# Routing work of batch 0 placed at other steps of attention's last units

### What is the reference?

```python
h = _layernorm(x) * (1 + ca) + sa
x = x + ga * _L0_attn_ref(h, Wq, Wk, Wv)          # scores, softmax, values per head
h = _layernorm(x) * (1 + cb) + sb                  # "rows": normed, turned
# _L0_ffn_ref(h):
scores = sigmoid(h @ gate_w.T)                     # "logits", then scores
sfc = scores + gate_bias
# best 2 of 4 groups by the sum of their top 2, then the top 4 experts of those
topk_w = topk_w / (topk_w.sum(-1) + 1e-20)         # "combine" weights
y = einsum(silu(g) * u, down_proj, combine_w) + shared expert
x = x + gb * y
```

### What was edited?

The constants are set relative to `LAST_ROWS` for rows and logits: rows turned at 237 and 238 (with a wait for the last maxima), logits at 240 (matmuls at 239), weights turned at 251 and 253. VectorE does the norm whole at step 234, and cuts the weights from step 251, one part of the helper a step, the rest after the loop and ahead of the last `invert`. ScalarE's root stays at step 234.

```diff
--- before.py
+++ after.py
@@ -574,8 +574,8 @@
 
             READY = OUT - 1
             LAST_ROWS = max(k for k in range(ALL_STEPS) if asked_for(k))
-            NORMED, ROWS_TURNED, LOGITS, WEIGHTS_TURNED = LAST_ROWS + 1, (ALONE + 1, ALONE + 2), ALONE + 4, ALONE + 13
-            assert UNITS % BUFFERS == 1 and LAST_ROWS < ALONE
+            ROWS_TURNED, LOGITS, WEIGHTS_TURNED = (LAST_ROWS + 3, LAST_ROWS + 4), LAST_ROWS + 6, (ALONE + 11, ALONE + 13)
+            assert UNITS % BUFFERS == 1 and LOGITS < ALONE + STEPS // 2
 
             def score_bank(use):
                 return use % SCORES if use < FIRST_USE[ALONE] else (use - FIRST_USE[ALONE]) % ALONE_BANKS
@@ -691,11 +691,7 @@
                             dve.wait_ge(S["a_v_ops"], UNITS)
                             dve.wait_ge(S["a_scores"], bank_use((UNITS - 2) * STEPS, 0) + 1)
                             dve.wait_ge(S["a_added"], 2 * GROUPS)
-                            normed = ready_norm(dve, ready_chain, S, "p_", 0, 0)
-                            for _ in range(3):
-                                next(normed)
-                        if k == NORMED:
-                            all_of(normed)
+                            all_of(ready_norm(dve, ready_chain, S, "p_", 0, 0))
                         for c in range(2):
                             if k == ROWS_TURNED[c]:
                                 dve.wait_ge(S["p_xT"], c + 1)
@@ -710,10 +706,14 @@
                         if k > LOGITS:
                             for _ in range(4):
                                 next(routed, None)
-                    all_of(routed)
+                        if k == WEIGHTS_TURNED[0]:
+                            all_of(routed)
+                            dve.wait_ge(S["p_zero"], 1)
+                            weights = ready_weights(dve, ready_chain, S, "p_", 0, c_parts0, READY)
+                        if k >= WEIGHTS_TURNED[0]:
+                            next(weights, None)
+                    all_of(weights)
                     invert(2 * UNITS - 1, LAST_OUT)
-                    dve.wait_ge(S["p_zero"], 1)
-                    all_of(ready_weights(dve, ready_chain, S, "p_", 0, c_parts0, READY))
 
                 @block.scalar
                 def _(act):
@@ -1221,7 +1221,9 @@
                             values(k - 2)
                         for c in range(2):
                             if k == ROWS_TURNED[c]:
-                                if c:
+                                if c == 0:
+                                    pe.wait_ge(S["a_freed"], ROWS * UNITS)
+                                else:
                                     pe.wait_ge(S["p_hT"], 1)
                                 pe.wait_ge(S["p_xn"], 4 * (c + 1))
                                 for n in range(4):
@@ -1233,12 +1235,11 @@
                                 last = pe.matmul(ps[:, READY, n * E0:(n + 1) * E0], hT[:, n * P:(n + 1) * P], router[:],
                                                  start=True, stop=True)
                             last.then_inc(S["p_logits"], 1)
-                        if k == WEIGHTS_TURNED:
-                            turn_weights(0)
+                        if k in WEIGHTS_TURNED:
+                            turn_weights(WEIGHTS_TURNED.index(k))
                     values(ALL_STEPS - 2)
                     values(ALL_STEPS - 1)
                     turn_out(LAST_OUT, 2 * UNITS - 1)
-                    turn_weights(1)
             S.end()
```

### Where does the old version spend its time?

How to read it: one execution, slowest core, us unless ns; L and a number is a source line. 1 busy time by engine, 2 the same in 40 slices (tenths; PEclk the granted TensorE clock), 3 DMA queues, 4 the chain that set the end, 5 groups by cost and what they waited for, 6 DMA issues and landing times. The chain is left out here.

```text
span 1682.3 us, 21472 instructions
## 1 busy us (share of the span) xinstructions
PE 1353.3 (80%) x7398; PEld 759.8 (45%) x7398; DVE 1280.4 (76%) x2052; ACT 952.7 (57%) x1776; POOL 605.0 (36%) x630
## 2 busy tenths in 40 slices
PE   5798889888888888888799999999997656108980
PEld 4022222222222222212388888888996555106760
DVE  5887888788878888893679889788655687716974
ACT  2157888788777888887465555654554111204652
POOL 4432002400231003333156556555654011472562
PEclk8569999999999999999799999999998777558995
DMA  3110211021112111000000000000000300014115
GB/s 112 49 37 29 75 45 39 14 82 47 47 47 83 59 59 59 20 2 1 1 1 1 1 0 1 1 1 1 1 1 1 104 15 14 32 53 127 42 42 154
DMA packets 65711, 63.02 MB, mean 37 GB/s; under 512 B 8578, under 2 KB 57186, under 8 KB 65218
## 3 DMA queue, kind: packets, MB, share of 16 engines
q1 hardware_dynamic: 60177, 51.74, 10.4%
q0 software_dynamic: 4096, 8.92, 1.5%
q10 hardware_dynamic: 1329, 0.98, 0.2%
HBM read 35.01 MB, written 26.21 MB: 36 GB/s over the span
## 5 line engine op out<-in xcount | busy, mean ns | idle before, releaser
L520 DVE TENSOR_REDUCE row_max<-psum 128x1 f32<-128x1024 f32 x512 | 603.2, 1219 | 108.7 <-PE psum L513 97.3
L813 ACT ACTIVATE prob<-psum 128x512 f32<-128x512 f32 x1024 | 532.7, 609 | 155.8 <-PE psum L1146 155.4
L513 PE MATMUL psum<-k_ops,q_ops 48*128 48x512 bf16 x1024 | 350.7, 405 | 12.6 <-DVE row_max L520 9.8
L1146 PE MATMUL psum<-q_ops,k_ops 51*128 51x512 bf16 x1024 | 306.8, 390 | 52.3 <-ACT prob L813 36.5
L121 POOL TENSOR_TENSOR act_low<-acts,act_high 128x512 fp32r<-128x512 f32 (+1 forms) x200 | 261.1, 1306 | 194.7 <-ACT act_high L1417 194.4
L1177 PE MATMUL psum<-prob,v_ops 128*32 128x512 f32 x2048 | 277.0, 614 | 22.3 <-ACT oT L777 22.3
L1146 PEld LDWEIGHTS psum<-q_ops,k_ops 51*128 51x128 bf16 x1024 | 74.7, 94 | 376.2 <-ACT prob L813 272.3
L1411 ACT ACTIVATE gated<-psum 128x512 f32<-128x512 f32 (+1 forms) x200 | 119.5, 597 | 161.0 <-PE psum L117 159.2
L1487 DVE TENSOR_TENSOR prod<-gated,psum 128x512 f32<-128x512 f32 x176 | 120.8, 686 | 78.2 <-PE psum L117 50.0
L1417 ACT ACTIVATE act_high<-acts 128x512 fp32r<-128x512 f32 (+1 forms) x200 | 124.9, 625 | 37.5 <-DVE acts L1490 34.6
L1490 DVE TENSOR_TENSOR acts<-prod,psum 128x512 f32<-128x512 f32 x176 | 120.9, 687 | 6.1
(11 more groups left out here) (350 smaller groups left out, 2277.8 us busy)
## 6 DMA issues: line engine op xcount, KB each, us to landing
slots<-zeros SPq DMA_DIRECT2D x8, 576.0 KB, 5.0
slots_raw<-slots SPq DMA_DIRECT2D x8, 576.0 KB, 7.2
choice_outs<-zeros SPq DMA_DIRECT2D x8, 512.0 KB, 7.2
expert_raw<-in_w_dram SPq DMA_DIRECT2D x16, 256.0 KB, 5.6
got<-choice_outs SPq DMA_DIRECT2D x8, 512.0 KB, 7.2
k_ops<-k_parts SPq DMA_DIRECT2D x31, 96.0 KB
q_ops<-q_parts SPq DMA_DIRECT2D x31, 96.0 KB
q_parts<-partq SPq DMA_DIRECT2D x18, 128.0 KB
```

The lines of the kernel that those rows point to most:

```text
L513: last = pe.matmul(wide_bank(m)[:, c, :], q_ops[u % BUFFERS][rows, p, n * P:(n + 1) * P], k_ops[u % BUFFERS][rows, p, c * BANK:(c + 1) * B ...
L520: dve.tensor_reduce(rows[:, column(i):column(i) + 1], wide_bank(m).rearrange("p a n -> p (a n)"), axis=AX, op=ALU.max).then_inc(S["a_freed ...
L813: act.activation(prob[k % PROBS][:, h, :], ps[:, score_bank(use), :], ACT.Exp).then_inc(S["a_exp"], 1)
L1146: pe.matmul(ps[:, score_bank(use), :], k_ops[u % BUFFERS][rows, p, n * P:(n + 1) * P], q_ops[u % BUFFERS][rows, p, c * BANK:(c + 1) * BANK ...
```

### How fast was the old version?

| what | value |
|---|---|
| time, median of 3 | 1687.29 us (1686.37 to 1687.84) |
| time of the profiled execution | 1684.23 us |
| its span | 1682.3 us |
| mean granted TensorE clock | 0.902 |
| TensorE matmul busy | 1353.3 us (80%) |
| VectorE busy | 1280.4 us (76%) |
| ScalarE busy | 952.7 us (57%) |
| GpSimd busy | 605.0 us (36%) |

### Faster or slower?

Faster: a run takes 0.54% less time than it did.

| what | before | changed |
|---|---|---|
| time, median | 1687.78 us (6 runs, 1686.37 to 1688.52) | 1679.15 us (6 runs, 1674.74 to 1681.01) |
| ratio, with its 95% interval | | 0.9946 (0.9933 to 0.9959) |
| time of the profiled execution | 1684.23 us | 1674.74 us |
| its span | 1682.3 us | 1672.9 us |
| mean granted TensorE clock | 0.902 | 0.905 |

What follows compares the result with a forecast made beforehand. Attention's end was taken as bound by ScalarE's exponentials and TensorE's scores, then VectorE's routing chain and last weight cuts; 3.15 + 0.8 + 4.55 - 0.3 = 8.2 us less, 1687.3 to 1679.1 us, range 1676.5 to 1682.0.

Steps and rivals of the forecast that it cites:

- TensorE's wait for the routing chain, 3.15 us, and 0.8 us of low clock behind it: At step 253: logits four steps sooner end the routing chain near 799 us, removing 3.15 us idle and 0.8 us slow clock.
- The cuts of the weights behind the last addition: End of attention: weights cut during steps 251 to 255, so GpSimd's addition ends the stage, 4.55 us less.
- The turn of the weights inside step 251: Step 251, where TensorE refills the score banks: turning weights on the path costs some 0.3 us.
- They cost there what they save in steps 241 to 243; I count zero: Turned rows (0.66 us for four turns) and logits (1.96 us), moved to steps 237 to 239: net cost zero.
- one way to the other side: Three-bank steps stall, TensorE's clock stays low, about 1 us lost per step over some ten: 1688 us; chance of slower 0.02.

### Why was the prediction right in its total and wrong in one step?

Predicted were 8.2 us less, 1679.1 us, in a range of 1676.5 to 1682.0; the median was 1679.15 us. The main cause is the one forecast, in two places: TensorE no longer waits for the routing chain (4.9 us less between steps 253 and 255), and VectorE's last cuts of the weights no longer end the stage (4.3 us less behind step 255). But the moved work was not free, where the prediction had counted zero.

**TensorE's wait for the routing chain, 3.15 us, and 0.8 us of low clock behind it: right, and a little more.** Before, TensorE sat idle 3.15 us at step 253 until VectorE had routed batch 0. In the changed kernel the chain ends at 801.8 us and TensorE turns the weights at 805.8 without a wait. The chain was forecast to start near 776 and end near 799 us; it started at 779.1, some 3 us later, since the stretch up to step 240 had grown by 6.0 us (the moved work and the lower clock); TensorE turned the weights late enough for that to cost nothing. The start of step 253 to that of step 255 went from 8.5 to 3.6 us, that is 4.9 us. Of these, 3.15 us are the wait, and some 1.7 us, twice the estimate, are clock: after the idle time the turn took 1.02 instead of 0.60 us and step 254 took 2.83 instead of 1.54 us, at 1.2 instead of 2.4 GHz (four score matmuls 1.04 against 0.61 us). With rows and logits alone moved, this stretch was 3.6 us too; with the weights alone moved it stayed at 8.5 us, with a wait of 3.08 us. So it is the earlier logits that take it away.

**The cuts of the weights behind the last addition, 4.55 us: right.** Before, VectorE's last part ended at 826.34 us, after GpSimd's last addition at 821.79. Now the parts are done at 813.1 and the addition, at 819.1, ends the stage. The start of step 255 to that of the feed-forward stage went from 13.1 to 8.8 us, 4.3 us less. With only the weights moved it was 9.7 us, with only rows and logits moved 13.1: it is the earlier cuts that take it away.

**The turn of the weights inside step 251, 0.3 us: right in kind, but it measured 0.6.** Steps 250 to 253 took 9.91 instead of 9.35 us, 0.6 us more. In a third trace of the same instructions (the changed kernel with four copies added behind them) they took 11.16 us, with step 250 at a granted clock of 0.75 instead of 1.00, so this term is 0.6 us only where the clock is up.

**"They cost there what they save in steps 241 to 243; I count zero" for the turned rows and the logits: this step failed.** The reason given with it, that TensorE is on the path where only three score banks alternate, was sound for the price, but not for what comes back. At 2.4 GHz a group of four turns added 0.65 us to its step (3.11 against 2.45 us) and the logits 1.65 us (4.34 against 2.69 us, in the traces of the two kernels with a delay added behind these steps), 3.0 us for two groups and the logits. At 1.2 GHz it was 1.05, 1.05 and 3.5 us, 5.6 us together, as the kernel with rows and logits alone moved shows. What came back in steps 240 to 250 was only 2.2 us in the changed kernel and 2.8 us in that one: behind step 240 there are six banks and ScalarE's exponentials set the pace (steps 247 to 249 took 1.96 us each in all eight traces), so that part of the same work had cost nothing there. ScalarE in the kernel before, through steps 246 to 249:

```profile
789.50 9.51 ACT L813 ACTIVATE prob<-psum 128x512 f32<-128x512 f32 x19
```

The net is a loss of about 0.8 us (3.0 - 2.2) at the higher clock and 2.8 us at the lower one. In the changed kernel one group of turns stood at the low clock and the clock fell during the logits (4.68 against 2.70 us for their step), which makes it 3.7 - 2.2 = 1.5 us.

The terms as measured are then 4.9 + 4.3 - 0.6 - 1.5 = 7.1 us. The first pair of traces, from ScalarE's root at step 234 to the start of the feed-forward stage, shows 4.9 us, since the kernel before had the higher clock in two steps in which the changed one had the lower, 2.3 us that belong to no part of the change (1.0 us in step 236, ahead of any moved matmul, and 1.3 us in step 237). Another trace of the kernel before had the lower clock there, and against it the changed kernel gains 8.5 us in the same stretch.

That the total came out at 8.6 us, so near to 8.2, is thus partly luck: about 7 us are accounted for by the change, and nearly as much is in play with the clock. The part behind the start of the feed-forward stage, with the same instructions, took from 852.5 to 856.7 us over eight traces of six kernels, longest in the two traces where the granted clock was lowest (0.86 against 0.87), and the part ahead of the root 753.2 to 756.0 us. A delay of 1.7 us at the end of attention went with a part 1.9 us shorter behind it in the kernel before and 4.2 us longer in the changed one, in one trace each.

The timed runs say it more plainly. In its largest batch, 19 runs, the kernel before took 1678.95 to 1682.20 us in the 7 runs with a mean granted clock of 0.902 to 0.906, and 1686.53 to 1689.59 us in the other 12, eleven of them at 0.897: 6.5 us between the medians of the two groups, with no instruction changed. In the batch before that one all eight of its runs were at 0.897 or 0.898, while the changed kernel never ran below 0.900. The five runs of the changed kernel at 0.905 took 1674.5 to 1676.2 us, and the kernel before at 0.905 or 0.906 took 1679.0 to 1681.1 us, in another batch: near the same clock some 5 us are left. Whether the change itself raises the clock of a whole run, or the kernel before met the lower clock by chance in those batches, no run decides.

What stays open: with rows and logits alone moved the kernel took 1680.45 us against 1689.02, with the weights alone 1680.99. These gains of 8.9 and 7.4 us, with intervals of some 3 us to either side, are larger than what their own stretches show (about 1 to 4 us each), and their sum is larger than the whole change brings (9.1 and 11.0 us in two batches). All eight runs of the kernel before that they are measured against were at the low clock just named, and theirs were not (0.900 to 0.907), which would make up such a difference; no trace ties the two together. Which of the two parts is worth more can be read from the stretches (4.9 us less 1.5 for the one, 4.3 us less 0.6 for the other), not from these times.

The prediction named one way to the other side: the moved work stalls the three-bank steps, and TensorE's clock drops there and stays low. Low clock in these steps did occur, but not for that reason: it began in step 235, while TensorE sat idle for ScalarE's two table loads, ahead of the moved matmuls, and one of two traces of the kernel before had it from there past step 240, at 3.75 instead of 2.45 us a step. With it the root to step 240 took 26.6 us in the kernel with rows and logits alone moved and 21.0 us in the kernel before. The moved work then cost 2.8 us on balance, not the whole gain.

### What carries over to other kernels?

Moving work out of a serial wait pays what the wait shows, and it can be read from the start times of the same two steps on both sides of it; but a move to earlier steps is not free because it saves in later ones: price it where it lands by the engine that paces those steps, and what it frees by the engine that paces the others. A gain below half a per cent must be looked for in the stretch that the change touches, with two traces of each kernel, since identical instructions elsewhere moved by 4 us with the clock that they were granted. Set the timed runs beside their mean clocks too: a median hides that one kernel took 1680 or 1687 us. When two chains end a stage, compute the end of both, and then the gap is the most that shortening the later one can bring.

### What did the runs show of the hardware that was not expected?

The granted clock alone moved a stretch of identical instructions from 16.3 to 21.0 us (root to step 240 in two traces of the kernel before), with one step of three banks at 2.45 or 3.75 us. Over whole runs of that kernel, 19 in one batch, a mean granted clock of 0.902 to 0.906 went with 1679.0 to 1682.2 us and 0.897 with 1686.5 to 1689.6 us.

Sixteen router matmuls of 128x16 with their weight loads took 1.96 us at 2.4 GHz and 3.60 us at 1.2 GHz.

VectorE and GpSimd slowed one another where routing overlaps with cutting the down weights into parts. VectorE in the changed kernel:

```profile
794.60 0.69 DVE L343 TENSOR_REDUCE rank<-ahead 128x32 f32<-128x512 f32 x1
...
795.93 1.09 DVE L340 TENSOR_TENSOR tied<-masked 128x512 f32<-128x512 f32 x1
797.06 1.66 DVE L341 TENSOR_TENSOR tied<-tied,below 128x512 f32<-128x512 f32 x1
798.75 0.69 DVE L342 TENSOR_TENSOR ahead<-ahead,tied 128x512 f32<-128x512 f32 x1
```

and GpSimd at the same time:

```profile
795.41 1.07 POOL L944 CAST down_high<-down_raw 128x512 fp32r<-128x512 f32 x1
796.56 1.61 POOL L121 TENSOR_TENSOR down_low<-down_raw,down_high 128x512 fp32r<-128x512 f32 x1
```

In the kernel before, with GpSimd idle, VectorE's comparison into `tied` and its product of `tied` and `below` took 0.69 us each; with VectorE idle, GpSimd's two instructions took 0.61 and 1.28 us. The Trainium skill ("SBUF — State Buffer", SBUF: two separate sides) says that a VectorE instruction with two inputs in SBUF and a GpSimd instruction that reads SBUF exclude one another for the whole instruction; the trace agrees in that the product ended 0.55 us after GpSimd's subtraction. The two VectorE instructions cost the chain about 1.4 us together and the path nothing, as the chain ended 4 us ahead of its reader.
